# Delta-rule block: the output moved into the inversion loop, the first block elimination split between GpSimd and VectorE

## The chip, the cores and the metric

One core of a Trainium2 chip. The metric is the time of one execution in microseconds (us) on the device; of the kernel before, three runs gave 1356.37, 1361.63 and 1361.77, median 1361.63. The engines are called PE (TensorE), DVE (VectorE), ACT (ScalarE), POOL (GpSimd) and SP (SyncE, which here only issues DMAs).

## The reference, cut to what matters

Two layers of two attentions and a feed-forward part each, on x of 2048 rows of 128. The change touches one of the parts, a gated delta rule with 8 batches of 256 rows, 4 heads, keys of 32 and values of 64 (after a norm, projections, a short convolution and the norms of q and k):

```python
def _step(S, inp):
    q_t, k_t, v_t, g_t, b_t = inp
    S = S * jnp.exp(g_t)[..., None, None]
    v_eff = (v_t - jnp.einsum('bhk,bhkv->bhv', k_t, S)) * b_t[..., None]
    S = S + k_t[..., None] * v_eff[..., None, :]
    o_t = jnp.einsum('bhk,bhkv->bhv', q_t, S)
    return (S, o_t)
...
o = o * jax.lax.rsqrt(jnp.mean(o * o, -1, keepdims=True) + EPS) * norm_w
o = o * g_out * jax.nn.sigmoid(g_out)
return x + o.reshape(B, T, DV) @ Wo
```

## The kernel before

Eight stages follow each other, each made of blocks; a block has one instruction list per engine and ends with a barrier of all engines. The delta rule is stage 6, and its last three blocks matter here. All its tensors are float32 with 128 rows of the batch on the partitions: 16 tiles, two for each of the 8 sequences.

`delta_decay_block` (L1712) ends with the decay rates and, on DVE, with v times beta for all tiles at once (L1824); POOL makes k times beta (`kb`, L1767).

`delta_rule_block` (L1827) works on chunks of 128 rows, so that the recurrence becomes the inverse of a lower triangular matrix 128x128 per tile and head. It has three phases.

1. Decay stage, tile by tile (n = 0 to 15). PE turns q, k and kb (`turn`), ACT copies them (`keep_turned`), PE multiplies (`products_of`), DVE makes the decay matrix with a scan over a row that was broadcast by DMA (`scan(n + 2)`, L2161) and multiplies it in (`decay(n)`, L2169 and L2170: `LT` and `AT`). SP stores each `LT` to DRAM (`lt_planes`, L1942), loads the next broadcast row (`load_spread`, L1927), and after every second tile loads the 32x32 diagonal blocks of that sequence (L1949), one block per partition. Three broadcast rows are in flight at a time.
2. Block elimination on POOL: the 32x32 blocks are inverted row by row, two batches of four sequences each, 128 blocks on 128 partitions. Each of 31 rows is a product (L1979) and a subtraction (L1981), and each instruction waits for the one before it; a last copy (L1982) turns the blocks. SP stores both forms (L1957) into `inverse_planes` and, for each sequence, loads `lower`, `M` and `MT` (L1933, L1935) into a ring of three (`load_inverse`). The second batch uses the same buffers and waits until the first is stored.
3. The loop over steps, written by hand for each engine: in step s PE works on the inversion of sequence s (`below` and `gain`, two levels, 32 to 64 to 128) and between these pieces on the solution of sequence s-1 (`solve`, `output`, `read_state`) and on the rest of s-2. ACT copies PE's results to SBUF (`keep_below`, `keep_solved`), DVE adds the gains and keeps the state and the output (`add_gain`, `state`, `right_side`, `output`). Nothing is queued out of order: a wait holds all that stands behind it on its engine.

`delta_output_block` (L2230) then takes the output of all 16 tiles: squares on ACT, sums on DVE, times gate on POOL, root, reciprocal and two more operations, the multiply by the inverse root on DVE, then for each pair of tiles four transposes (L2279), a copy (L2263), eight matmuls as the profile counts them (four products, each a pair, L2289) and the sum onto x (L2314).

## Time and profile before

| | |
|---|---|
| time of the profiled execution | 1361.59 us |
| its span on the core | 1359.9 us |
| median of three runs | 1361.63 us |
| PE busy | 924.0 us (68%) |
| DVE busy | 750.6 us (55%) |
| ACT busy | 493.8 us (36%) |
| POOL busy | 433.0 us (32%) |
| delta rule block | first instruction at 1022.90, last ends at 1237.58 us |
| output block | first instruction at 1238.68; next block at 1266.15 us |

The profile is one execution. Times in the rows count from the start of the span. The sum of the busy times is far above the span, as several engines work at a time; so no engine's total says what a part of the kernel costs, and the stage in question has to be looked at by itself.

### The profile page before, as it was taken

The page shows a single profiled execution, that of the slowest core. Times are in us where ns is not written, and L with a number is a line of the kernel's source. Part 1 is how long each engine was busy: PE and PEld are TensorE (multiplying, and loading weights), DVE is VectorE, ACT ScalarE, POOL GpSimd, SP SyncE. Part 2 cuts the span into 40 slices and gives each one's busy share as a digit, 9 for nine tenths or more (in the row PEclk, how much of TensorE's full clock was granted, in tenths as well). Part 3 has the DMA queues.
Part 4 walks back from the last instruction along what each step waited for, and adds up shares of the span by engine and source line. Part 5 has one row for each costly group of instructions (what it writes and reads, how often), then busy time and mean ns, then how long its engine had stood idle before and what let it go on. Part 6 is the DMA issues. An engine that isn't in the chain of part 4 may idle for free. (4 is left out here: it accounts for less than half of the span.)

```text
span 1359.9 us, 18369 instructions
## 1 busy us (share of the span) xinstructions
PE 924.0 (68%) x5933; PEld 731.1 (54%) x5933; DVE 750.6 (55%) x1933; ACT 493.8 (36%) x1189; POOL 433.0 (32%) x547
## 2 busy tenths in 40 slices
PE   3179999972956898898459473663805329994275
PEld 3137777861744676676437362442404229994254
DVE  6824333234446776674534747886987503235786
ACT  2144554510421667667224133331831001112232
POOL 3313222313633232231156202433040866002343
PEclk8669999975987999999669677786955559995698
DMA  2099900010110000000111100000006474510000
GB/s 70 1 307 116 118 7 1 1 32 21 45 57 1 1 1 1 1 1 1 32 49 46 43 1 1 1 1 0 1 1 156 123 167 84 153 32 0 0 8 24
DMA packets 102828, 58.01 MB, mean 43 GB/s; under 512 B 30224, under 2 KB 95888, under 8 KB 102608
## 3 DMA queue, kind: packets, MB, share of 16 engines
q1 hardware_dynamic: 99792, 50.81, 17.9%
q0 software_dynamic: 2944, 6.04, 1.8%
q8 instruction: 50, 0.82, 0.3%
q14 instruction: 42, 0.34, 0.1%
HBM read 35.89 MB, written 20.94 MB: 42 GB/s over the span
## 5 line engine op out<-in xcount | busy, mean ns | idle before, releaser
L1218 POOL TENSOR_TENSOR at_qkT<-at_part 128x512 f32<-128x512 f32 x48 | 61.0, 1270 | 144.1 <-DVE at_part L1285 144.1
L824 POOL TENSOR_SCALAR_AFFINE_SELECT cha_pr<-cha_pr 128x256 f32<-128x256 f32 x128 | 51.6, 411 | 149.9 <-ACT cha_pr L976 149.9
L1313 DVE TENSOR_REDUCE at_negm<-at_ps_s 128x1 f32<-128x256 f32 (+1 forms) x144 | 45.8, 360 | 80.0 <-PE at_ps_s L1164 73.9
L1022 DVE RECIPROCAL cha_rden<-cha_ps_o 128x4 f32<-128x4 f32 x64 | 11.7, 183 | 141.4 <-PE cha_ps_o L892 141.4
L1243 ACT ACTIVATE at_pr<-at_ps_s,at_negm 128x256 f32<-128x256 f32 (+1 forms) x144 | 60.3, 424 | 81.0 <-DVE at_negm L1313 58.2
L976 ACT ACTIVATE cha_pr<-cha_ps_s 128x384 f32<-128x384 f32 x128 | 58.7, 488 | 36.2 <-PE cha_ps_s L874 36.2
L1160 PE MATMUL at_ps_s<-at_qkT 128*128 128x256 f32 (+1 forms) x288 | 68.6, 349 | 0.0
L427 POOL DMA_INDIRECT moe_xs<-x_rows,m_source x46 | 44.3, 964 | 60.9 <-POOLq L69 47.5
L1187 PE MATMUL at_ps_o<-at_V,at_prT 128*128 128x128 f32 x448 | 61.7, 275 | 0.0
L2015 PE MATMUL dlr_ps_g<-dlr_inverse,dlr_lower 128*128 128x128 f32 x256 | 35.5, 296 | 35.7 <-DMA dlr_inverse<-inverse_planes 35.7
L518 ACT ACTIVATE moe_h<-moe_hb 128x512 f32<-128x512 f32 x46 | 29.0, 630 | 82.7 <-DVE moe_hb L549 82.7
L436 POOL DMA_INDIRECT y_rows<-moe_ys,m_target x46 | 45.1, 980 | 41.5 <-DVE moe_ys L553 36.0
L1254 ACT ACTIVATE at_pr<-at_pr,at_inv 128x256 f32<-128x256 f32 (+1 forms) x144 | 58.1, 458 | 0.1
L549 DVE TENSOR_TENSOR moe_hb<-moe_ps_h,early_b 128x512 f32<-128x512 f32 x46 | 31.8, 692 | 45.9 <-PE moe_ps_h L471 45.9
L1135 PE MATMUL at_ps_q<-all_xnT,early_w_qk 128*128 128x256 f32 x192 | 53.3, 408 | 4.6 <-DVE at_part L1285 4.6
L890 PE MATMUL cha_ps_o<-cha_V,cha_pr 128*128 128x128 f32 x256 | 55.0, 297 | 2.0 <-DVE cha_o L1023 2.0
L1187 PEld LDWEIGHTS at_ps_o<-at_V,at_prT 128*128 128x128 f32 x448 | 55.7, 192 | 0.1
L1146 PE MATMUL at_ps_v<-at_w_vo,all_xnT 128*128 128x512 f32 (+1 forms) x96 | 43.3, 535 | 18.3 <-ACT at_V L1228 10.7
L471 PE MATMUL moe_ps_h<-early_W,moe_xsT 128*128 x92 | 53.7, 673 | 2.0 <-DVE moe_xsT L543 1.7
L2015 PEld LDWEIGHTS dlr_ps_g<-dlr_inverse,dlr_lower 128*128 128x128 f32 x256 | 33.8, 209 | 36.6 <-issue 35.8
L2123 ACT ACTIVATE dl_q<-dlr_ps_g 32x128 f32<-32x128 f32 (+1 forms) x48 | 14.7, 306 | 104.4 <-PE dlr_ps_g L2015 104.2
L890 PEld LDWEIGHTS cha_ps_o<-cha_V,cha_pr 128*128 128x128 f32 x256 | 41.1, 194 | 17.3 <-issue 16.0
(427 smaller groups left out, 2698.5 us busy)
## 6 DMA issues: line engine op xcount, KB each, us to landing
inverse_planes<-all_zeros SPq DMA_DIRECT2D x1, 8256.0 KB, 76.5
dlr_inverse<-inverse_planes SPq DMA_DIRECT2D x32, 256.0 KB, 4.1
dlr_spread<-decay_rows SPq DMA_DIRECT2D x16, 256.0 KB, 3.9
lt_planes<-all_xnT SPq DMA_DIRECT2D x16, 256.0 KB, 2.5
dlr_lower<-lt_planes SPq DMA_DIRECT2D x16, 256.0 KB, 3.4
early_W<-in_L_ffn_W SPq DMA_DIRECT2D x1, 2048.0 KB, 10.7
early_b<-in_L_ffn_b SPq DMA_DIRECT2D x1, 2048.0 KB, 15.2
x_rows<-all_xn SPq DMA_DIRECT2D x8, 256.0 KB, 2.3
```

The lines of the kernel that those rows point to most:

```text
L471: nc.tensor.matmul(ps_h[:, j % 2, :], lhsT=xsT[:, j // GROUP % 2, j % GROUP * P:(j % GROUP + 1) * P], rhs=g.W1[:, bass.ds(expert[j] * F_, ...
L824: nc.gpsimd.affine_select(out=diag, in_=diag, compare_op=ALU.is_ge, fill=0.0, base=0, pattern=[[0, 2], [1, P]], channel_multiplier=-1).the ...
L890: nc.tensor.matmul(out[:, 0], lhsT=p[:, 0:P], rhs=v[:, 0], start=True, stop=True)
L976: nc.scalar.activation(pr[:, i % SR, :], ps_s[:, i % GR, 0:T + P], ACT.Exp).then_inc(expd, 1)
L1135: ins = nc.tensor.matmul(ps_q[:, i % 2, u % 2 * T:(u % 2 + 1) * T], lhsT=w.qk[:, u * D:(u + 1) * D], rhs=g.xnT[:, b * T:(b + 1) * T], star ...
L1160: ins = nc.tensor.matmul(out, lhsT=qkT[:, b % NBUF, h, j * P:(j + 1) * P], rhs=qkT[:, b % NBUF, k, 0:out.shape[1]], start=True, stop=not c ...
L1187: ins = nc.tensor.matmul(summed_into(i, j), lhsT=prT[:, i % 2, m * P:(m + 1) * P], rhs=V[:, b % NBUF, k, h * D:(h + 1) * D], start=(h == 0 ...
L1218: nc.gpsimd.tensor_tensor(qkT[:, b % NBUF, 2 * c:2 * c + u, :].rearrange("p u t -> p (u t)"), part[:, i % 2, 0, 0:u * T], part[:, i % 2, 1 ...
L1243: ins = nc.scalar.activation(pr[:, i % SOFT, span(j)], ps_s[:, i % 2, span(j)], ACT.Exp, bias=negm[:, i % SOFT, j:j + 1], accum_out=total[ ...
L1254: ins = nc.scalar.activation(pr[:, k, span(j)], pr[:, k, span(j)], ACT.Copy, scale=inv[:, k, j:j + 1])
L1313: ins = nc.vector.tensor_reduce(negm[:, k, j:j + 1], ps_s[:, i % 2, span(j)], AX, ALU.max, negate=True)
L2015: ins = nc.tensor.matmul(ps_x[:, c, h * P:(h + 1) * P], lhsT=lower[:, q % RING, c, h, :], rhs=M(q, c)[:, h, :], start=True, stop=True)
```

## The change

- The multiply of v by beta leaves DVE in the decay block; ACT does it in the decay stage, four operations per tile (one per head) behind `keep_turned(n)`. PE's first `solve` waits for all of them.
- The first batch's elimination is split by columns: POOL does columns 0 to 3 (`LEFT`), DVE columns 4 to 31, each with its own scratch. DVE does it after `decay(10)` and `scan(12)` (`MIDWAY` = 10), with tiles 11 to 15 still to come. The second batch stays on POOL alone.
- The first batch's `M` blocks are stored by SP before its work for tile 11, its `MT` blocks by ACT behind its work for tile 12. `lower` of the first three sequences is loaded by SP behind tile 9. After the decay stage SP loads `M` and ACT loads `MT` of sequences 0 to 2. For later sequences SP loads `lower` of both tiles first, then `M`, then `MT`.
- The output block is gone. Its work is done in the loop for one sequence at a time, with two tiles of PSUM of its own (`ps_h`, `ps_y`) and the dead `kb` as SBUF: squares, mean and gate one step behind the rest of the output, transposes and product another step behind. The loop has 11 steps instead of 10. The multiply of the output by the gate moves from POOL to DVE.

```diff
-            dve.wait_ge(beta_ready, 1)
-            vh = d.v[:].rearrange("p n (h v) -> p (n h) v", v=HV_)
-            link(nc.vector.tensor_tensor(vh, vh, d.beta[:].rearrange("p n h -> p (n h)").unsqueeze(2).to_broadcast([P, NH, HV_]), ALU.mult))
...
+        LEFT = 4
+        MIDWAY = 2 * BATCH + 2
+        outer = s.sb("outer", [NB, (BS - LEFT) * LEFT + (BS - LEFT) * (BS - LEFT) // 4])
+        outer_left, outer_right = outer, outer[:, (BS - LEFT) * LEFT:]
...
+        spare = d.kb[:].rearrange("p n k -> p (n k)")
+        square = spare[:, 0:2 * VC].rearrange("p (h v) -> p h v", v=HV_)
+        oT = spare[:, 2 * VC:2 * VC + 4 * P]
+        w_o = spare[:, 2 * VC + 4 * P:2 * VC + 4 * P + 2 * D]
+        mean, root, inv, newton = (s.sb(name, [P, 2 * DH_]) for name in ("mean", "root", "inv", "newton"))
...
+        ps_h = s.ps("ps_h", [P, 512])
+        ps_y = s.ps("ps_y", [P, 512])
...
+        def eliminate(link, engine, b, scratch, first, end):
+
+            for row in range(first, BS - 1):
+                last = min(row + 1, end)
+                below, wide = BS - 1 - row, last - first
+                factor = block_LT[:, b, row, row + 1:].unsqueeze(2).to_broadcast([NB, below, wide])
+                final = block_M[:, row, first:last].unsqueeze(1).to_broadcast([NB, below, wide])
+                product = scratch[:, 0:below * wide].rearrange("p (t j) -> p t j", j=wide)
+                link(engine.tensor_tensor(product, factor, final, ALU.mult))
+                rows = block_M[:, row + 1:, first:last]
+                link(engine.tensor_tensor(rows, rows, product, ALU.subtract))
+            return engine.tensor_copy(block_MT[:, first:end, :], block_M[:, :, first:end].rearrange("p t s -> p s t"))
...
+            def load_lower(p):
                 for c in range(2):
                     if p >= RING:
                         sp.wait_ge(u_made, 2 * (p - RING) + c + 1)
                     sp.dma_start(lower[:, p % RING, c], planes(g.lt_planes, lt_plane(p, c), DH_)).then_inc(inverse_in[p % RING][c], 16)
-                    for k, to in enumerate((M(p, c), MT(p, c))):
-                        sp.dma_start(to, planes(g.inverse_planes, inverse_plane(p, k, c), DH_)).then_inc(inverse_in[p % RING][c], 16)
+
+            def load_inverse(p, k):
+                to = MT if k else M
+                for c in range(2):
+                    sp.dma_start(to(p, c), planes(g.inverse_planes, inverse_plane(p, k, c), DH_)).then_inc(inverse_in[p % RING][c], 16)
+
+            def blocks_away(p, k):
+                at = p % BATCH * SB
+                blocks = block_MT if k else block_M
+                sp.dma_start(diagonals(g.inverse_planes, inverse_plane(p, k, 0), 2 * DH_), blocks[at:at + SB]).then_inc(blocks_out[p], 16)
 
             for n in range(SPREADS):
                 load_spread(n)
             for n in range(2 * SEQS):
                 p, c = divmod(n, 2)
+                if n == MIDWAY + 1:
+                    sp.wait_ge(g.inverse_cleared, 16)
+                    sp.wait_ge(left_ready, 1)
+                    sp.wait_ge(right_ready, 1)
+                    for k in range(BATCH):
+                        blocks_away(k, 0)
                 sp.wait_ge(decayed, 2 * n + 1)
                 sp.dma_start(planes(g.lt_planes, lt_plane(p, c), DH_), LT[:, n % LTS]).then_inc(lt_out[n], 16)
...
-            sp.wait_ge(g.inverse_cleared, 16)
-            for b in range(BATCHES):
-                mine = range(b * BATCH, (b + 1) * BATCH)
-                sp.wait_ge(blocks_ready, b + 1)
...
+                    if p == BATCH:
+                        for early in range(RING):
+                            load_lower(early)
+            for p in range(BATCH):
+                if p >= RING:
+                    load_lower(p)
+                sp.wait_ge(blocks_out[p], 32)
+                load_inverse(p, 0)
+                if p >= RING:
+                    load_inverse(p, 1)
+            sp.wait_ge(left_ready, 2)
+            for p in range(BATCH, SEQS):
+                blocks_away(p, 0)
+                blocks_away(p, 1)
+            for p in range(BATCH, SEQS):
+                load_lower(p)
+                sp.wait_ge(blocks_out[p], 32)
+                load_inverse(p, 0)
+                load_inverse(p, 1)
...
+                pool.wait_ge(identity_made, b + 1)
                 pool.wait_ge(blocks_in[b], 16 * BATCH)
...
+                eliminate(link, nc.gpsimd, b, outer_left, 0, BS if b else LEFT).then_inc(left_ready, 1)
...
+                if n == 0:
+                    pe.wait_ge(v_scaled, 2 * SEQS)
...
+            def turn_out(r):
+
+                pe.wait_ge(gated, r + 1)
+                if r:
+                    pe.wait_ge(out_stored, r)
+                for c in range(4):
+                    ins = nc.tensor.transpose(ps_h[:, c * P:(c + 1) * P], d.gate[:, 2 * r + c // 2, c % 2 * P:(c % 2 + 1) * P], g.ident[:])
+                ins.then_inc(out_turned, 1)
+
+            def project(r):
+
+                pe.wait_ge(out_stored, r + 1)
+                if r:
+                    pe.wait_ge(added, r)
+                else:
+                    pe.wait_ge(weighted, 1)
+                for j in range(2):
+                    for c in range(2):
+                        ins = nc.tensor.matmul(ps_y[:, j * D:(j + 1) * D], lhsT=oT[:, (2 * j + c) * P:(2 * j + c + 1) * P],
+                                               rhs=w_o[:, c * D:(c + 1) * D], start=(c == 0), stop=(c == 1))
+                ins.then_inc(out_made, 1)
...
+            for step in range(SEQS + 3):
+                q, r, last, out = step, step - 1, step - 2, step - 3
...
                 if finish:
                     output(r, 0)
+                if out >= 0:
+                    turn_out(out)
                 if invert:
                     below(q, FIRST + 1, 0)
                     below(q, FIRST + 1, 1)
                 if finish:
                     read_state(r)
+                if out >= 0:
+                    project(out)
...
+            def scale_values(n):
+                for h in range(DH_):
+                    part = d.v[:, n, h * HV_:(h + 1) * HV_]
+                    ins = nc.scalar.activation(part, part, ACT.Copy, scale=d.beta[:, n, h:h + 1])
+                ins.then_inc(v_scaled, 1)
+
             for n in range(2 * SEQS):
                 keep_turned(n)
-            for step in range(SEQS + 1):
-                q, r = step, step - 1
-                invert, finish = q < SEQS, r >= 0
+                scale_values(n)
+                if n == MIDWAY + 2:
+                    act.wait_ge(g.inverse_cleared, 16)
+                    act.wait_ge(left_ready, 1)
+                    act.wait_ge(right_ready, 1)
+                    for p in range(BATCH):
+                        nc.scalar.dma_start(diagonals(g.inverse_planes, inverse_plane(p, 1, 0), 2 * DH_),
+                                            block_MT[p * SB:(p + 1) * SB]).then_inc(blocks_out[p], 16)
+            for p in range(RING):
+                act.wait_ge(blocks_out[p], 32)
+                for c in range(2):
+                    nc.scalar.dma_start(MT(p, c), planes(g.inverse_planes, inverse_plane(p, 1, c), DH_)).then_inc(inverse_in[p % RING][c], 16)
+            for step in range(SEQS + 3):
+                q, r, last, out = step, step - 1, step - 2, step - 3
+                invert, finish = q < SEQS, 0 <= r < SEQS
                 if invert:
                     keep_below(q, FIRST, 0)
                     keep_below(q, FIRST, 1)
                 if finish:
                     keep_solved(r, 0)
+                if 0 <= last < SEQS:
+                    act.wait_ge(o_ready, 2 * last + 2)
+                    nc.scalar.activation(square.rearrange("p h v -> p (h v)"), d.o[:, 2 * last:2 * last + 2, :].rearrange("p n v -> p (n v)"),
+                                         ACT.Square).then_inc(squared, 1)
+                if out >= 0:
+                    act.wait_ge(out_turned, out + 1)
+                    nc.scalar.activation(oT, ps_h[:], ACT.Copy).then_inc(out_stored, 1)
                 if invert:
                     keep_below(q, FIRST + 1, 0)
                     keep_below(q, FIRST + 1, 1)
+                if 0 <= last < SEQS:
+                    act.wait_ge(mean_ready, last + 1)
+                    nc.scalar.activation(root[:], mean[:], ACT.Sqrt).then_inc(root_ready, 1)
                 if finish:
                     keep_solved(r, 1)
 
...
+            def mean_square(r):
+                dve.wait_ge(squared, r + 1)
+                link(nc.vector.tensor_reduce(mean[:], square, AX, ALU.add))
+                nc.vector.tensor_scalar(mean[:], mean[:], 1.0 / HV_, EPS, ALU.mult, ALU.add).then_inc(mean_ready, 1)
+
+            def gate_output(r):
+                gate = d.gate[:, 2 * r:2 * r + 2, :].rearrange("p n (h v) -> p (n h) v", v=HV_)
+                link(nc.vector.tensor_tensor(gate, gate, d.o[:, 2 * r:2 * r + 2, :].rearrange("p n (h v) -> p (n h) v", v=HV_), ALU.mult))
+                dve.wait_ge(root_ready, r + 1)
+                rsqrt_refined(link, nc, inv[:], root[:], mean[:], newton[:])
+                nc.vector.tensor_tensor(gate, gate, inv[:].unsqueeze(2).to_broadcast([P, 2 * DH_, HV_]), ALU.mult).then_inc(gated, 1)
+
+            def add_output(r):
+                dve.wait_ge(out_made, r + 1)
+                x = g.x[:, 2 * r:2 * r + 2, :]
+                nc.vector.tensor_tensor(x, ps_y[:, 0:2 * D].rearrange("p (n d) -> p n d", n=2), x, ALU.add).then_inc(added, 1)
+
...
             for n in range(2 * SEQS):
                 decay(n)
                 if n + 2 < 2 * SEQS:
                     scan(n + 2)
+                if n == MIDWAY:
+                    dve.wait_ge(identity_made, 1)
+                    dve.wait_ge(blocks_in[0], 16 * BATCH)
+                    eliminate(link, nc.vector, 0, outer_right, LEFT, BS).then_inc(right_ready, 1)
             dve.wait_ge(turned, 2 * SEQS)
             nc.vector.memset(X, 0.0).then_inc(x_zeroed, 1)
+            nc.vector.tensor_scalar(w_o, d.w_o[:].rearrange("p c e -> p (c e)"), d.norm_w[:], None, ALU.mult).then_inc(weighted, 1)
+            for step in range(SEQS + 3):
+                q, r, last, out = step, step - 1, step - 2, step - 3
...
+                if 0 <= last < SEQS:
                     output(last)
                 if invert:
                     add_gain(q, FIRST, 0)
...
                 if finish:
                     state(r)
                     right_side(r)
+                if 0 <= last < SEQS:
+                    mean_square(last)
                 if invert:
                     add_gain(q, FIRST + 1, 0)
                     add_gain(q, FIRST + 1, 1)
-
+                if out >= 0:
+                    add_output(out)
+                if 0 <= last < SEQS:
+                    gate_output(last)
...
-        delta_output_block(nc, g, d)
```

## Rows read from the trace of the kernel before

**Rows 1.** Busy time by stage: decay stage, the gap behind it, the loop

```profile
core 0: us, PE busy (x) PEld busy (x) DVE busy (x) ACT busy (x) POOL busy (x), PEclk, DMA share, GB/s
...
1022.90:1079.70 56.80, 32.89 (x304) 23.67 (x304) 42.59 (x57) 7.86 (x16) 22.85 (x33) 0.50 0.65 165
...
1079.70:1111.60 31.90, 0.00 (x0) 0.03 (x1) 0.00 (x1) 0.00 (x0) 21.18 (x40) 0.50 0.42 78
...
1111.60:1223.14 111.54, 111.37 (x890) 110.00 (x891) 33.02 (x72) 19.68 (x61) 32.62 (x59) 0.93 0.42 112
```

**Rows 2.** Order of time around the end of the decay block (start, length)

```profile
1013.57 3.75 POOL L1767 TENSOR_TENSOR dl_kb<-dl_k,dl_beta 128x2048 f32<-128x2048 f32 x1
...
1014.49 7.12 DVE L1824 TENSOR_TENSOR dl_v<-dl_v,dl_beta 128x4096 f32<-128x4096 f32 x1
```

**Rows 3.** Order of time of POOL, DVE and SP's queue in the decay stage and elimination

```profile
1056.72 0.78 POOL L1979 TENSOR_TENSOR dlr_outer<-dlr_block_LT,all_xn 128x31 f32<-128x31 f32 x1 [31.43 <-DMA dlr_block_LT<-lt_planes]
...
1059.16 1.37 DVE L2161 TENSOR_TENSOR_SCAN dlr_DT<-dlr_spread,all_d_ident 128x512 f32<-128x512 f32 x1 [0.51 <-DMA dlr_spread<-decay_rows]
...
1059.53 1.17 POOL L1979 TENSOR_TENSOR dlr_outer<-dlr_block_LT,all_xn 128x112 f32<-128x112 f32 x1
...
1062.21 1.22 DVE L2161 TENSOR_TENSOR_SCAN dlr_DT<-dlr_spread,all_d_ident 128x512 f32<-128x512 f32 x1 [0.30 <-DMA dlr_spread<-decay_rows]
...
1076.27 0.69 DVE L2169 TENSOR_TENSOR all_xnT<-dlr_ps_g,dlr_DT 128x512 f32<-128x512 f32 x1 [1.35 <-issue]
...
1079.14 0.62 POOL L1979 TENSOR_TENSOR dlr_outer<-dlr_block_LT,all_xn 128x256 f32<-128x256 f32 x1
...
1079.35 0.33 SPq L1949 DMA_DIRECT2D dlr_block_LT<-lt_planes  x1
...
1079.84 0.73 POOL L1981 TENSOR_TENSOR all_xn<-all_xn,dlr_outer 128x256 f32<-128x256 f32 x1
...
1098.09 1.90 POOL L1982 COPY all_xn<-all_xn 128x1024 f32<-128x1024 f32 x1
...
1112.37 0.37 POOL L1979 TENSOR_TENSOR dlr_outer<-dlr_block_LT,all_xn 128x112 f32<-128x112 f32 x1
```

**Rows 4.** Groups by line (count, busy us, mean ns), and one chain on DVE in order of time

```profile
L75 DVE TENSOR_TENSOR dlo_newton<-dlo_inv 128x64 f32<-128x64 f32 x1 | 0.2, 226 | 0.0
...
L2309 DVE TENSOR_TENSOR dl_gate<-dl_gate,dlo_inv 128x1024 f32<-128x1024 f32 x4 | 4.6, 1220 | 0.0
...
L1752 ACT ACTIVATE dl_beta<-dl_logits 128x64 f32<-128x64 f32 x1 | 0.3, 256 | 0.0
...
L2263 ACT ACTIVATE dlo_oT<-dlo_ps_t 128x512 f32<-128x512 f32 x7 | 4.2, 598 | 9.8 <-PE dlo_ps_t L2279 9.8
...
995.87 1.52 DVE L1798 SCALAR_TENSOR_TENSOR dld_poly<-dld_poly,dld_r 128x64 f32<-128x64 f32 x6
```

**Rows 5.** Stores of the blocks, PE's first product of the loop, and landing times

```profile
1100.06 4.90 SPq L1957 DMA_DIRECT2D inverse_planes<-all_xn  x8
...
1111.61 2.04 PE L2015 MATMUL dlr_ps_g<-dlr_inverse,dlr_lower 128*128 128x128 f32 x8 [35.51 <-DMA dlr_inverse<-inverse_planes]
...
DMA to landing us min/median/max: 2.1/3.7/5.3
...
dlr_spread<-decay_rows SPq DMA_DIRECT2D x16, 256.0 KB, 3.9
```

**Rows 6.** One step of the loop by engine, and PE's last product of the rule

```profile
1142.10:1155.90 13.80, 13.80 (x121) 13.65 (x120) 4.50 (x10) 2.60 (x8) 5.80 (x12) 1.00 0.80 140
...
1235.08 1.97 PE L2058 MATMUL dlr_ps_t<-dlr_U,dlr_AT 128*128 128x64 f32 x8 [0.47 <-ACT dlr_U L2129]
```

**Rows 7.** Order of time in the output block and at the next block's start

```profile
1258.91 1.06 PE L2289 MATMUL dlo_ps_y<-dlo_w_o,dlo_oT 128*128 128x128 f32 x8
...
1260.24 1.06 PE L2289 MATMUL dlo_ps_y<-dlo_w_o,dlo_oT 128*128 128x128 f32 x8
...
1266.15 0.87 DVE L180 BATCH_NORM_STATS2 ffln_stats<-all_x 128x6 f32<-128x128 f32 x4 [0.78 <-PEq L69]
```

118 lines of the change are left out of this document (8 added, 110 removed).

## The prediction

> **What bounds the kernel now.** I read the busy time by stage first, then the order of time of each engine in the rule block, then the groups by line for prices. After 1022.9 us the rule block first makes the decayed products (until 1079.7), then waits with PE, DVE and ACT all at zero while POOL alone works for 31.9 us, then runs the inversion loop with PE busy in 111.37 of 111.54 us [rows 1]. The idle stretch is the first batch of the block elimination on POOL (31 rows, each a product and a subtraction that wait for each other, from 1056.72 to 1100.0), the eight stores of its blocks and the six loads per sequence behind them [rows 3, 5]; PE starts at 1111.61, released by the load of the inverse [rows 5]. In the loop the bound is PE's own issue: one sequence is 13.80 us, all PE, at a granted clock of 1.00 (the 2.4 GHz level), with DVE busy 4.50 and ACT 2.60 us [rows 6]. Behind the loop comes the output block, a chain through all engines, from PE's last product of the rule (1235.08 + 1.97 = 1237.05) to the next block at 1266.15: 29.1 us [rows 6, 7]. DVE's multiply of v by beta holds the end of the decay block: it takes 7.12 us, while POOL is done 4.3 us earlier [rows 2].
>
> **The rule that prices the split.** POOL and DVE get in each other's way. DVE's multiply of 4096 elements should take 0.16 + 4096 x 1.04 ns = 4.4 us by the slope between 64 elements (226 ns) and 1024 (1220 ns) [rows 4]; it took 7.12, and the missing 2.7 us are the time until POOL's instruction ends (1013.57 + 3.75 = 1017.32) less 0.14 [rows 2]. A POOL product of 112 elements took 1.17 us behind a scan on DVE instead of 0.37 [rows 3], and ended 0.17 us after that scan. So each waits for the other, but only with its streaming part (elements times slope); the fixed start-up of 0.14 us (DVE) or 0.19 (POOL) runs on beside it. I read the lock as one on the stream, not on the whole instruction. By the lock on the stream the sum is 1342, by one on whole instructions 1353 (rival A).
>
> The Trainium skill (SBUF — State Buffer, "Who interferes with whom") says that whoever issues first gets the shared port pair for the whole instruction and the other blocks fully. That rule speaks against this split; taken at its word it is rival A.
>
> **Part 1, multiply by beta moved to ACT.** 64 ACT operations of 128x64 at 0.26 us [rows 4], four per tile, behind each copy of the turned q, k, kb. They are covered: 16.4 us more on an engine busy 7.86 of 56.8 us [rows 1]. Without that cover they would cost 1.0 us a tile. The decay block now ends with POOL at 1017.32 instead of DVE at 1021.61: the rule block starts **4.3 us** earlier. POOL is late next.
>
> **Part 2, first elimination.** A batch has the sum over 31 rows of (31-row)(row+1) = 5456 elements per partition, each once in a product and once in a subtraction. POOL keeps columns 0 to 3: 1802 elements, 62 instructions. DVE gets 3654 elements, 54 instructions. DVE alone: a dependent instruction of 64 elements is repeated every 0.26 us ((1.52 - 0.23)/5 [rows 4]), so 54 x 0.195 + 7308 x 1.04 ns = 18.1 us, and 1.1 for the transposed copy of 896 elements (0.16 + 896 x 1.04 ns; at POOL's rate for such a copy, 1.90 per 1024 [rows 3], 1.7). POOL alone: 0.27 us fixed with its gap of 0.08, slopes 1.7 and 2.1 ns (256 elements, 0.62 and 0.73 [rows 3]): 62 x 0.27 + 1802 x 3.8 ns = 23.6 us. POOL starts when its four block loads are in, 1056.72 - 4.3 = 1052.4; DVE starts behind scan(12), which ended at 1062.21 + 1.22 = 1063.43 [rows 3], so at 1059.1. Contention: POOL streams 6.8 of its 23 us, so some 3 in 10 of DVE's 54 instructions meet one and lose about 0.06: 1 us. POOL loses two scans of 0.9 and 1.5 us to DVE. Both are done at E = **1079.5** (without contention 1078.3; with whole instructions excluded, rival A). Before, POOL had it at 1098.09 + 1.90 = 1100.0.
>
> But DVE has stopped for 20 us in the middle of the decay stage, so decay(11) to decay(15) come behind E. Before they took 1076.96 (1076.27 + 0.69) - 1063.43 = 13.5 us [rows 3]. Now SP puts four stores of blocks (4.90/8 = 0.61 each [rows 5]) ahead of lt store 11 and the spread for scan(14), and a spread lands 3.9 us after its issue [rows 5]: scan(14) starts at about E + 7.4, scan(15) at E + 11.0, decay(15)'s first half ends at E + 15.8. So the displaced tail costs 2.3 us more than before. The six loads of `lower` are issued at tile 9, under the elimination, when SP owes DVE nothing for 20 us; were the cover gone they would cost their 3 us of issue. ACT's four stores of the transposed blocks go out at E; its queue then has copy 13 and the products wait for decay(12) anyway. No row shows a store issued by ACT: lower bound SP's issue of 0.33 [rows 3], upper double SP's 0.61, and I take 0.61, as both send the same kind; at either end it is off the path.
>
> Then SP: last lt store, wait, block load 2.4 us after the decay (1079.35 - 1076.96 [rows 3]), 0.4 to the next issue, and only the two loads of M, since lower and MT were sent ahead; landing 3.7 us, the median of the inverse's loads [rows 5]. PE starts at E + 15.8 + 2.8 + 3.7 + 0.2 = E + 22.5 = 1102.0, instead of 1111.6: **9.6 us** earlier, the 4.3 included. Bounds: 1.6 us less or more by the fastest and slowest landing (2.1 and 5.3), and 2 more if the spreads queue behind ACT's stores. The X memset stays hidden in the same wait.
>
> The second batch still runs on POOL alone, but its last block load now comes at about E + 22 = 1102; with at most the 43.3 us that the first batch took before (1056.72 to 1100.0) and 6 of stores and landing it is home by 1151, and sequence 4 is asked for at 1102 + 4 x 13.8 = 1157 at the earliest: covered by 6 us. SP's loads for sequence p now wait for both solves of p-3, and still have a whole step.
>
> **Part 3, output in the loop.** Per sequence PE gets 4 transposes and 8 matmuls; at full clock the pair repeats every 1260.24 - 1258.91 = 1.33 us [rows 7]. Steps 3 to 7 are bound by PE: 5 x 1.33 = **+6.65 us**. In step 8 PE waits for ACT and DVE at every turn of the chain (0.47 us before the last product, at the lower clock level [rows 6]): turn_out falls in one such gap, and project, up to 1.97 us there, overruns another. Bounds 0 and 1.5, I take 0.6, as the gap for rhs is the longer kind (a product, two DVE operations).
>
> DVE gets per step a reduce and two multiplies of 512 elements (0.69 each by the slope above), a scale (0.17), four tiny operations (0.9) and the add (0.42): 3.6 us, so 8.1 of 15.1. Placed in order behind the last gains of a step, gate_output ends 2.4 us into the next step; output(last), next in DVE's queue, is asked for at 2.9, the first gain at 5.6, and PE's turn_out wants the result at 8.5. ACT gets 1.5 us beside its 2.60. So both are covered by PE; were that cover gone, mean_square's 0.9 us would sit ahead of the last gains and add up to 0.9 a step.
>
> **Part 4, the output block goes.** From PE's end at 1237.05: DVE output 0.5, ACT square 0.7, ACT oT(6) 0.6 (512 elements: 598 ns [rows 4]), project(6) 1.97 at the lower clock level (eight matmuls 1.97 [rows 6]), add 0.5, multiply 0.7, four small operations 0.9, multiply 0.7, transposes 1.2, oT 0.75, project(7) 2.0, add 0.5: 11.0 us, and 0.78 to the next block [rows 7] = 11.8, with step 8's 0.6 12.4. Against 29.1: **-16.7**.
>
> **Sum.** 1361.59 (the profiled execution; span 1359.9; median 1361.63, so the same) - 9.6 + 6.65 - 16.7 = **1342**.
>
> **Rivals.**
> A, the two eliminations exclude each other for whole instructions. Then the 16.2 us that DVE is busy (54 x 0.16 + 7308 x 1.04 ns), the 14 that POOL still has to be busy at 1059.1 and the handovers add up: 31 us from 1059.1, E = 1090.5, loop start 1113. It gives 1353. For: the 2.7 us lost by the multiply [rows 2]. Against: the 0.14 us that it did not lose, and the 112-element product that ended 0.17 us after the scan, too soon for a start from zero (0.37).
> B, the output in the loop costs double, because each step meets one wait (gate_output is only 0.5 us ahead of output(last), and small DVE operations may be longer than priced): 1.33 more for each of 5 steps, 1349. For: the slim margin. Against: PE wants DVE's output(last) only at 7.1 us into the step, so a slip of 4 us is still covered.
> C, the elimination buys nothing: DVE's 20 us and the late tail cancel it, PE starts at 1111.6 less 4.3: 1347. For: every microsecond by which DVE is slower at narrow blocks than my slope moves the start. Against: it takes an E 5 us later than the sum, and no row shows that.
> D, slower: waits inside the loop cost PE its clock. The loop runs at 1.00; behind it, where PE waits between short groups, eight matmuls take 1.97 us [rows 6], against 1.06 at the full level [rows 7]. If turn_out or project made PE wait in every step, steps 3 to 7 would run at the lower level, 5 x 15.1 = 75 us more: 1417; it passes 1361 once more than one and a quarter steps do. For it: three more waits in PE's queue. Against: each has over 0.5 us of lead, and PE has no gap in the loop.
>
> **How the numbers follow.** A change under 0.5% (6.8 us) can hardly be told from none here. My forecast 0.66, A 0.15, B 0.08, C 0.06, D 0.05. The forecast lies between 1335 and 1349: E's bounds -1.2/+3, landing -2/+3, tail +-2, decay stage +-2. A reaches 1354.5 with its own errors; the range 1335 to 1356 leaves out D and the worst of the rest. Faster by over 0.5% (below 1354.8): nearly all of the forecast, B and C, half of A: 0.84. Same: 0.11. Slower: D, 0.05.
>
> **What would show it.** The rule block starts near 1018.6; the last instruction of either elimination ends near 1079.5 (near 1090: A; DVE's instructions stretched to POOL's length); PE's first product of the loop at 1102; each loop step 13.8, from the fourth on 15.1 us, at a clock of 1.00; from PE's last product of the rule to the next block 12 us. A start of the loop behind 1108, a step over 16 us or an end chain over 15 us would prove the step wrong.

## The result and the profile after

The kernel after takes 1344.76 us, median of 5 executions (1343.6 to 1348.93), against 1360.65 of the kernel before on the same chip: ratio 0.990, 95% interval 0.988 to 0.993. The profiled execution is the one at 1344.76 us (span 1343.0). The forecast was 1342, in a range from 1335 to 1356. The total came out close, but that is luck: one large term was far off (the loop hardly starts earlier than before), and a gain that nobody had forecast made up for it.

Everything ahead of the change stands 0.97 us later in this profile (DVE's L1811 starts at 1008.69 instead of 1007.72). Times "after R" below are counted from that instruction, in each profile its own.

The busy time by stage (columns as in [rows 1]): the decay tiles up to the end of the elimination, the rest up to the loop, the loop's first step, the other steps.

```profile
1023.87:1080.70 56.83, 22.75 (x209) 16.19 (x209) 47.47 (x96) 15.12 (x54) 21.55 (x63) 0.50 0.56 142
1080.70:1111.50 30.80, 6.62 (x70) 4.86 (x70) 13.00 (x18) 4.09 (x15) 2.93 (x5) 0.50 0.76 171
1111.50:1122.00 10.50, 10.45 (x81) 10.45 (x81) 1.81 (x3) 1.83 (x6) 9.01 (x20) 0.86 0.38 114
1122.00:1237.10 115.10, 113.60 (x938) 110.71 (x937) 55.38 (x137) 28.79 (x79) 24.12 (x42) 0.97 0.30 79
```

The gap of 31.9 us with three engines at zero [rows 1] is now a stretch of 30.8 us in which DVE works 13.0. The elimination itself, DVE and POOL in order of time (DVE's start, then a product under contention, and the same shape at the end, where POOL's pieces are tiny):

```profile
1060.75 0.27 DVE L1937 TENSOR_TENSOR dlr_outer<-dlr_block_LT,all_xn 128x27 f32<-128x27 f32 x1
...
1062.92 0.44 DVE L1937 TENSOR_TENSOR dlr_outer<-dlr_block_LT,all_xn 128x96 f32<-128x96 f32 x1
...
1078.49 0.26 DVE L1937 TENSOR_TENSOR dlr_outer<-dlr_block_LT,all_xn 128x96 f32<-128x96 f32 x1
...
1079.73 0.39 POOL L1940 COPY all_xn<-all_xn 128x128 f32<-128x128 f32 x1
1080.66 0.92 DVE L1940 COPY all_xn<-all_xn 128x896 f32<-128x896 f32 x1
```

Both are done at 1081.58. That is 1080.6 on the clock of the prediction (0.97 us less), against 1079.5 forecast. Then comes what went wrong. This is DVE's and SP's order of time behind it (a "spread" is one of the broadcast rows that a scan needs):

```profile
1081.67 3.73 SPq L1964 DMA_DIRECT2D inverse_planes<-all_xn  x4
...
1085.45 1.38 SPq L1977 DMA_DIRECT2D lt_planes<-all_xnT  x1
...
1086.88 1.95 SPq L1948 DMA_DIRECT2D dlr_spread<-decay_rows  x1
...
1091.78 2.28 SPq L1948 DMA_DIRECT2D dlr_spread<-decay_rows  x1
...
1094.04 1.22 DVE L2252 TENSOR_TENSOR_SCAN dlr_DT<-dlr_spread,all_d_ident 128x512 f32<-128x512 f32 x1 [8.22 <-DMA dlr_spread<-decay_rows]
...
1100.68 1.23 DVE L2252 TENSOR_TENSOR_SCAN dlr_DT<-dlr_spread,all_d_ident 128x512 f32<-128x512 f32 x1 [4.23 <-DMA dlr_spread<-decay_rows]
...
1104.64 0.69 DVE L2260 TENSOR_TENSOR all_xnT<-dlr_ps_g,dlr_DT 128x512 f32<-128x512 f32 x1 [1.36 <-issue]
```

DVE waits 8.22 and 4.23 us for two spreads. The DMA part of the profile for 1081.6 to 1111.5 (KB each, median us from issue to landing) says why:

```profile
dlr_inverse<-inverse_planes ACTq DMA_DIRECT2D x6, 256.0 KB, 7.2
...
inverse_planes<-all_xn SPq DMA_DIRECT2D x4, 128.0 KB, 4.2
inverse_planes<-all_xn ACTq DMA_DIRECT2D x4, 128.0 KB, 4.7
dlr_spread<-decay_rows SPq DMA_DIRECT2D x2, 256.0 KB, 8.0
```

A spread lands 8.0 us after its issue (7.1 and 8.9) instead of 3.9 [rows 5], while eight stores and six MT loads on two queues are under way; e2 below shows what the MT loads alone have to do with it. PE's start of the loop, and two pieces of its first step with the clock:

```profile
1111.55 3.39 PE L2050 MATMUL dlr_ps_g<-dlr_inverse,dlr_lower 128*128 128x128 f32 x16 [7.08 <-DMA dlr_inverse<-inverse_planes]
...
1121.98 2.00 PE L2050 MATMUL dlr_ps_g<-dlr_inverse,dlr_lower 128*128 128x128 f32 x16
```

```profile
1111.50:1114.80 3.30, 3.25 (x17) 3.28 (x18) 0.00 (x0) 0.54 (x2) 2.75 (x8) 0.56 1.02 301
1114.80:1118.00 3.20, 3.20 (x32) 3.20 (x30) 0.69 (x1) 0.54 (x2) 2.73 (x7) 1.00 0.21 63
1134.89:1148.69 13.80, 13.80 (x120) 13.65 (x120) 4.92 (x10) 4.40 (x10) 12.01 (x24) 1.00 0.33 97
1163.82:1178.96 15.14, 15.14 (x133) 14.94 (x132) 7.60 (x21) 3.92 (x11) 0.00 (x0) 1.00 0.37 107
1178.96:1194.09 15.13, 15.13 (x132) 14.93 (x132) 7.58 (x21) 3.92 (x11) 0.00 (x0) 1.00 0.37 106
```

The loop starts 102.9 us after R; before, it was 103.9 [rows 5]. But the first step, from there to the next step's first product, takes 10.4 us where the kernel before took 16.7 (1111.61 to 1128.32): the clock is at its higher level from 1114.8 on. The last three lines are a step without and two with the output: 13.80 and 15.14, all PE, clock 1.00. The end, PE's and DVE's order of time:

```profile
1235.96 1.11 PE L2095 MATMUL dlr_ps_t<-dlr_U,dlr_AT 128*128 128x64 f32 x8 [0.48 <-ACT dlr_U L2192]
1237.94 0.66 PE L2117 MATMUL dlr_ps_h<-all_ident,dl_gate 128*128 128x128 f32 x4 [0.87 <-DVE dl_gate L2307]
...
1243.26 0.66 PE L2117 MATMUL dlr_ps_h<-all_ident,dl_gate 128*128 128x128 f32 x4 [2.68 <-DVE dl_gate L2307]
1244.60 2.08 PE L2129 MATMUL dlr_ps_y<-dl_kb 128*128 128x128 f32 x8 [0.69 <-ACT dl_kb L2228]
...
1248.34 0.87 DVE L180 BATCH_NORM_STATS2 ffln_stats<-all_x 128x6 f32<-128x128 f32 x4 [1.20 <-PEq L69]
```

From PE's last product of the rule (1237.07) to the next block it is 11.3 us, instead of 29.1 [rows 6, 7].

So the two spans differ by 16.9 us, made up of: +0.97 ahead of the change, -1.0 in the start of the loop, -6.3 in its first step, +6.4 in the other steps (115.09 against 108.73), -17.8 behind it, and +0.9 in the blocks that follow.

### The profile page after: what moved, and what is told of

Read it like the earlier page. It is cut to its first block and busy times, and to the rows that moved or that the text cites. A ratio compares the mean times of both kernels' runs of the same rounds, so it can differ in the third digit from the quotient of the medians.

```text
span 1343.0 us, 18522 instructions
## 1 busy us (share of the span) xinstructions
PE 917.5 (68%) x5933; PEld 724.0 (54%) x5933; DVE 769.3 (57%) x2038; ACT 509.4 (38%) x1264; POOL 406.5 (30%) x543
## 5 line engine op out<-in xcount | busy, mean ns | idle before, releaser
L890 PE MATMUL cha_ps_o<-cha_V,cha_pr 128*128 128x128 f32 x256 | 55.0, 297 | 2.0 <-DVE cha_o L1023 2.0
L209 POOL TENSOR_TENSOR ffln_rstd<-ffln_var_eps,all_neg_half 128x4 f32<-128x4 f32 x8 | 8.2, 1030 | 158.5 <-DVE ffln_var_eps L188 158.5
L1146 PE MATMUL at_ps_v<-at_w_vo,all_xnT 128*128 128x512 f32 (+1 forms) x96 | 43.3, 535 | 18.2 <-ACT at_V L1228 10.7
L891 PE MATMUL cha_ps_o<-cha_V,cha_pr 128*128 128x128 f32 x256 | 50.3, 279 | 0.0
L892 PE MATMUL cha_ps_o<-cha_V,cha_pr 128*128 128x128 f32 x256 | 50.1, 278 | 0.0
## 6 DMA issues: line engine op xcount, KB each, us to landing
inverse_planes<-all_zeros SPq DMA_DIRECT2D x1, 8256.0 KB, 73.1
early_W<-in_L_ffn_W SPq DMA_DIRECT2D x1, 2048.0 KB, 10.8
```

The lines of the kernel that those rows point to most:

```text
L890: nc.tensor.matmul(out[:, 0], lhsT=p[:, 0:P], rhs=v[:, 0], start=True, stop=True)
L891: nc.tensor.matmul(out[:, 1], lhsT=p[:, P:T], rhs=v[:, 0], start=True, stop=False)
L892: nc.tensor.matmul(out[:, 1], lhsT=p[:, T:T + P], rhs=v[:, 1], start=False, stop=True).then_inc(summed, 1)
```

## The experiments

Each was timed beside the kernel before on its chip. "Ratio" is to that, with its 95% interval. The first column of times is the end of the last instruction of the first batch's elimination, the second the start of the loop, both after R; then the pause of PE ahead of the loop and the length of the first step, all from the profiled execution. The last column runs from R to the first instruction of the next block. It holds all that the edits can touch, and none of what lies ahead of R or in the later blocks. R itself lay between 1002.35 (e8) and 1009.23 us (e7), though no kernel here differs ahead of it, and the medians may hold some of that. The column is one execution per kernel, and how far it varies from one to the next isn't known.

| kernel | median us | ratio | batch 1 done | loop starts | PE pause | first step | R to next block |
|---|---|---|---|---|---|---|---|
| before | 1360.65 | 1 | 92.3 | 103.9 | 35.5 | 16.7 | 258.4 |
| after | 1344.76 | 0.990 [0.988, 0.993] | 72.9 | 102.9 | 7.1 | 10.4 | 239.7 |
| e1 five spread buffers | 1338.49 | 0.984 [0.981, 0.987] | 70.2 | 96.5 | 14.7 | 15.0 | 237.3 |
| e2 MT loads later | 1343.51 | 0.989 [0.986, 0.991] | 73.4 | 101.7 | 9.8 | 15.1 | 242.4 |
| e3 no split | 1344.60 | 0.989 [0.986, 0.992] | 89.8 | 100.0 | 29.6 | 15.0 | 240.8 |
| e4 DVE alone | 1348.21 (one) | - | 75.9 | 105.1 | 7.3 | 11.0 | 242.7 |
| e5 before, 24 dummies | 1359.62 | 0.999 [0.997, 1.001] | 92.1 | 102.5 | 2.5 | 16.2 | 255.4 |
| e6 after, 24 dummies | 1342.36 | 0.987 [0.984, 0.990] | 73.1 | 102.0 | 0.2 | 9.3 | 238.8 |
| e7 no output in the loop | 1355.76 | 0.997 [0.995, 0.999] | 73.4 | 102.9 | 7.5 | 10.4 | 251.4 |
| e8 five buffers, early M | 1339.90 | 0.985 [0.982, 0.988] | 70.6 | 88.9 | 6.8 | 10.8 | 238.1 |
| e9 beta alone | 1354.37 | 0.998 [0.995, 1.000] | 88.4 | 99.5 | 35.7 | 15.4 | 251.7 |
| e10 before, 46 dummies | 1357.79 | 1.000 [0.997, 1.002] | 91.9 | 102.8 | 0.7 | 15.4 | 254.9 |
| e11 = e8, batch 2 split in part | 1329.41 | 0.980 [0.976, 0.983] | 69.9 | 88.5 | 6.9 | 10.8 | 225.4 |
| e12 = e8, batch 2 split in full | 1333.91 | 0.982 [0.979, 0.985] | 70.3 | 88.5 | 6.5 | 10.9 | 229.5 |

**e1, are the late spreads the loss?** With five buffers no spread is loaded behind the elimination; the small tiles of the loop move into the spread's memory to make room.

```
-        SPREADS = 3
+        SPREADS = 5
...
-        from_state = s.sb("from_state", [P, 2, VC])
-        U = s.sb("U", [P, 2, VC])
+        from_state, U = (spread[:, k, :].rearrange("p (a v) -> p a v", a=2) for k in range(2))
```

> The changed kernel with five broadcast rows in flight instead of three (the rows for tiles 14 and 15 are asked for before the elimination; their place is made by keeping rhs, U, S and from_state in the same memory). If the late rows are what stretched the decay tail after the elimination (23.7 us from the end of DVE's copy to the end of the last LT, against 15.8 forecast), scan(14) and scan(15) no longer wait, the tail takes 12 to 14 us, and PE's first product of the loop comes 7 to 10 us earlier: time 1335 to 1339 against 1344.8. If something else holds the start (the loads of M and MT themselves, which then compete with fewer others), the start moves by under 3 us and the time stays above 1342.

DVE's order of time has no wait on DMA any more behind the copy, the decay tail ends 83.3 us after R instead of 97.2, and still PE stands 14.7 us waiting for M:

```profile
1079.33 1.23 DVE L2251 TENSOR_TENSOR_SCAN dlr_DT<-dlr_spread,all_d_ident 128x512 f32<-128x512 f32 x1
...
1083.50 1.23 DVE L2251 TENSOR_TENSOR_SCAN dlr_DT<-dlr_spread,all_d_ident 128x512 f32<-128x512 f32 x1
```

```profile
1102.35 3.75 PE L2049 MATMUL dlr_ps_g<-dlr_inverse,dlr_lower 128*128 128x128 f32 x16 [14.71 <-DMA dlr_inverse<-inverse_planes]
```

The start moves 6.3 us (102.9 to 96.5), the first step gives 4.6 back, and the way from R to the next block is 2.4 us shorter. The median falls by 6.3, but in the profiled execution 2.9 of that lie ahead of R, where nothing was changed. The late spreads were a cause of the late start. The next one, M's loads, stands right behind them.

**e2, do the MT loads crowd them out?** ACT sends its MT loads only when the last spread has been scanned.

```
+            act.wait_ge(scanned, 2 * SEQS)
             for p in range(RING):
                 act.wait_ge(blocks_out[p], 32)
```

> The changed kernel with one wait more: ACT issues its six loads of MT only when the last scan is done. Theory 1, the MT loads (1.5 MB on ACT's queue) fill the DMA engines while the two broadcast rows are under way: the rows then land in 4 to 5 us instead of 7 and 9, the decay tail shortens by 5 to 6 us, and part of it is given back as MT lands with M: start 1 to 4 us earlier. Theory 2, it is SP's own queue (four stores and an LT store ahead of the row, 5 us of issue) and the stores' small packets: scan(14) stays at 12.5 us behind the end of the elimination, scan(15) moves by under 2 us, and the start comes later, by up to 4 us, since MT is now the last to land.

The two spreads land 5.0 us after their issue (median) instead of 8.0. DVE's waits shrink from 8.22 and 4.23 to 6.48 and 1.58 us, and the tail ends 3.9 us earlier after R. So the six MT loads were behind most of the late landing and about a third of the waiting. Part of the rest is SP's own issue ahead of the first spread (four stores in 3.73 us and an LT store in 1.38, in the kernel after); what remains was not separated. The loop starts only 1.2 us earlier, the first step is 4.7 us longer, and R to the next block is 2.8 us longer. The medians can't be told apart.

**e3 and e4, what does the split buy?** In e3 POOL has all columns of the first batch and DVE none; in e4 DVE has all and POOL none. The lines are e3's, which also moves the first batch's stores behind the decay stage.

```
-                eliminate(link, nc.gpsimd, b, outer_left, 0, BS if b else LEFT).then_inc(left_ready, 1)
+                eliminate(link, nc.gpsimd, b, outer_left, 0, BS).then_inc(left_ready, 1)
...
-                    eliminate(link, nc.vector, 0, outer_right, LEFT, BS).then_inc(right_ready, 1)
```

> The changed kernel without the split: POOL alone eliminates the first batch behind the decay stage as before, DVE does not stop; the blocks still go out on two queues, lower is still loaded early, and beta and output stay as changed. Theory 1 (the split's gain was eaten by the late decay tail): elimination ends near 1098, blocks and two loads of 5 us each behind it, PE starts at 1108 to 1112, as with the split (1111.55), and the time lies within 3 us of the changed kernel; so the early start of PE is nowhere near the 9.6 us forecast and not the split's doing. Theory 2 (the split carries the gain, the rest of the start chain is as slow as before): PE starts at 1117 or later and the time is 6 us or more above the changed kernel.

> The changed kernel with all columns of the first batch on DVE and none on POOL. It measures DVE's price without POOL beside it: 62 instructions by 0.195 us and 10912 elements by 1.04 ns are 23.4 us, and 0.9 for the copy. If contention with POOL had cost DVE 1 to 2 us in the changed kernel (19.9 us measured for what is 18.1 by the same formula), the formula fits here within 0.5 us. If the slope is wrong for narrow blocks instead, DVE takes 25.5 us or more here too. Time: DVE stops 4.5 us longer, so 3 to 6 us above the changed kernel.

Without the split the elimination is done 16.9 us later (89.8 against 72.9), and yet the loop starts 2.8 us **earlier**: DVE had finished the decay stage long before, and behind POOL's copy there are only stores and loads. The split pulls the elimination forward and pushes the decay tail behind it. Its only gain is the first step (10.4 against 15.0). R to the next block is 1.1 us shorter with the split, and the medians are 1344.6 and 1344.8. DVE alone with all columns is done only 3.0 us later than the two together. Its 62 instructions took 23.3 us (23.4 by the prediction's formula), so the formula's price without a neighbour is right, and the 1.8 us by which DVE's 54 instructions were over 18.1 in the kernel after go with POOL working beside them.

**e5, e6 and e10, the clock of the first step.** Dummies are transposes of the identity on PE ahead of the loop, into a tile that nobody reads. There are 24 in the kernel before (e5), 24 in the kernel after (e6) and 46 in the kernel before (e10). The lines are e6's; in e5 and e10 PE first waits for the stores of the first sequence's blocks.

```
+            for k in range(WARM):
+                nc.tensor.transpose(ps_h[:, 0:P], g.ident[:], g.ident[:])
             for step in range(SEQS + 3):
```

> The kernel before, with 24 transposes of the identity on TensorE (a tile nobody reads) between the last block of the first batch and the loop. In the kernel before TensorE stood idle for 35 us ahead of the loop and its first step took 16.7 us, with a granted clock of 0.50; in the kernel after it stood idle 7 us and the first step took 10.4 us. Clock theory (the granted clock at the loop's start follows from what TensorE did just ahead of it): the first step takes 10.5 to 12 us and the run is 4 to 6 us faster than before. Rival (the first step is short for another reason, such as fewer transfers beside it): first step 16 to 17 us, time within 1 us of before.

> The kernel after, with the same 24 transposes ahead of the loop. Clock theory: the profiled run of after already had its first step at 1.00 of the clock from 3.3 us on, so that at most 1 to 2 us are left there (1342 to 1344), and executions with a late clock vanish: the spread of the times narrows. Rival: no change at all, or 2 us slower, since the transposes stand ahead of the first matmul in the queue.

> The kernel before with 46 dummy transposes in place of 24, so that TensorE has no pause between them and the loop's first matmul. With 24 there was a pause of 2.5 us, the clock fell back to 0.50 and the first step took 18 us. Clock theory: with no pause the first step takes 10.5 to 11.5 us and the run is 4 to 6 us faster than before, about 1355 us. Rival (what the clock does in the loop's first 10 us does not hang on the work directly ahead of it): first step 15 to 18 us, 1360 us.

In e10 the clock does rise under the dummies (first line). It is down again in a stretch of 8 us in which PE has no gap (second line), and later back up (third line). PE had paused 0.65 us ahead of its first eight products and 1.27 behind them, for the two halves of M. In e6 the loop began 0.2 us behind the last dummy and had no further pause in its first step (the two lines of the second view: the dummies, then the first step):

```profile
1104.50:1110.50 6.00, 4.08 (x35) 3.65 (x33) 0.00 (x0) 0.54 (x2) 4.80 (x10) 1.00 1.01 292
1112.00:1120.00 8.00, 8.00 (x39) 8.00 (x39) 1.38 (x2) 0.54 (x2) 6.98 (x14) 0.50 0.98 291
1122.00:1128.00 6.00, 6.00 (x56) 6.00 (x56) 0.85 (x2) 1.77 (x6) 5.32 (x9) 1.00 0.08 22
```

```profile
1104.80:1110.20 5.40, 5.38 (x24) 4.98 (x24) 1.91 (x2) 0.00 (x0) 0.52 (x3) 0.50 0.58 149
1110.40:1119.60 9.20, 9.20 (x80) 9.17 (x80) 1.81 (x3) 1.83 (x6) 7.87 (x18) 0.98 0.42 121
```

Neither e5 nor e10 changed the median, and their first steps are 16.2 (e10's expectation has 18 for it) and 15.4 us instead of the 10.5 to 12 expected: my clock theory failed there. R to the next block is 3.0 and 3.5 us shorter in these two profiles, of which the first step makes 0.5 and 1.3. e6 has the shortest first step, but its median (1342.36, from 1339.75 to 1345.93) can't be told from the kernel after.

**e7, the third part taken back.** The output is a block of its own again; beta and the split stay.

```
         delta_rule_block(nc, g, d)
+        delta_output_block(nc, g, d)
```

> The kernel after without its third part: the output is again a block of its own behind the loop, while beta's scaling and the two elimination engines stay. This gives the third part's price alone. The prediction's terms were +1.33 us in each of five steps and +0.6 in the eighth, and -17.3 us behind the loop, together -10.1 us net: 1344.8 + 10.1 = 1354.9 us, steps of 13.8 us throughout, and the next block 29 us behind the last product. Rival (the third part gives more, as the loop's start gave little): 1358 to 1360 us.

The median is 1355.76 against 1344.76, so the third part is worth 11.0 us, where 10.1 were forecast. By the two ratios, each against the kernel before on its own chip, it is 9.0 us, and by R to the next block 11.8.

**e9, beta alone.** The kernel before with only v's scaling moved to ACT.

```
-            link(nc.vector.tensor_tensor(vh, vh, d.beta[:].rearrange("p n h -> p (n h)").unsqueeze(2).to_broadcast([P, NH, HV_]), ALU.mult))
...
+                scale_values(n)
```

> The kernel before with the first part of the change alone: the 4.21-us multiply by beta leaves DVE and is done on ScalarE in pieces of 64 columns behind each tile's copy. Forecast: -4.3 us (the multiply's 4.21 us and its wait stood ahead of the rule block on the path to the loop), 1355.8 us. Rival (the front of the rule block is bound by something else, or the loop's first product waits for the scaled values): no change, 1360 us. If it gives all 4.3, then the split of the elimination has given nothing net, since the kernel after without its third part was measured at 1355.8 us.

The loop starts at 99.5 after R instead of 103.9: 4.4 us, 4.3 were forecast. Its ratio says 3.4 us, but the interval reaches 1.000, as its executions spread from 1344.95 to 1363.74. (The multiply that goes took 7.12 us in the profile, not 4.21 as the expectation has it; 4.3 of them lie behind POOL's end [rows 2].) Its first step is a slow one, with the clock at 0.50 for 12 us of busy PE:

```profile
1106.00:1118.00 12.00, 11.91 (x54) 11.61 (x55) 1.38 (x2) 1.07 (x4) 10.43 (x21) 0.50 0.99 297
```

Beside e3: the early `lower` loads and the second queue bring little by themselves. From the end of the elimination to the loop it is 10.2 us in e3 and 11.1 in e9, and the loop starts at 100.0 against 99.5.

**e8, M earlier.** e1, and SP issues the M loads of the first two sequences behind LT stores 13 and 14, ahead of its waits for the last stores.

```
+                if n in (13, 14):
+                    sp.wait_ge(blocks_out[n - 13], 32)
+                    load_inverse(n - 13, 0)
```

> The kernel after with five spread buffers and, besides, the M loads of the first two sequences issued by SP behind the LT stores of tiles 13 and 14, ahead of its waits for the last stores. With five buffers alone the loop started 14.7 us after its other conditions, held by M, and its first step took 15.0 us; 1338.5 us in all. Queue theory (those loads were late because SP stood behind the last waits, not because of the DMA): start of the loop 7 to 9 us earlier, 1330 us, and 1326 us if the shorter pause of TensorE also gives a first step of 10.4 us. Rival (the DMA queues are full and M lands no earlier, or the last tiles' stores are pushed back by it): 1336 to 1340 us.

The loop starts 7.7 us earlier than in e1 and its first step is 4.2 shorter, 11.9 us in all. Yet the median is no better (1339.9 against 1338.5), nor is R to the next block (238.1 against 237.3). POOL's order of time for the second batch, and PE's ahead of the fifth step:

```profile
1099.86 0.24 POOL L1936 TENSOR_TENSOR dlr_outer<-dlr_block_LT,all_xn 128x31 f32<-128x31 f32 x1 [16.24 <-DMA dlr_block_LT<-lt_planes]
...
1137.49 1.99 POOL L1939 COPY all_xn<-all_xn 128x1024 f32<-128x1024 f32 x1
```

```profile
1142.98 1.06 PE L2084 MATMUL dlr_ps_t<-dlr_spread,dlr_inverse 128*128 128x64 f32 x8
...
1152.24 3.78 PE L2053 MATMUL dlr_ps_g<-dlr_inverse,dlr_lower 128*128 128x128 f32 x16 [8.20 <-DMA dlr_inverse<-inverse_planes]
```

PE stands 8.20 us for the second batch's inverse and comes back at the lower clock level (sixteen products in 3.78 us, where they take 2.0 at 1.00). The fourth step is 8.4 us longer than in e1 and the fifth 2.0 longer. The other 2.3 us go behind the start of the eighth step, and no run shows why. POOL's second batch (39.6 us from first product to the copy's end) plus 12.8 us of stores and loads is the bound as soon as the loop starts earlier.

**e11 and e12, the second batch split as well**, with DVE's rows in pieces between its sums of the first three steps. With blocks of 32 rows, e11's pieces covered rows 4 to 14 of DVE's 28 columns and left out rows 15 to 30 (the expectation's 12 columns are an error), so that its inverses are wrong and its time is that of less work. e12 has all rows, POOL 8 columns and DVE 24.

```
-                eliminate(link, nc.gpsimd, b, outer_left, 0, BS if b else LEFT).then_inc(left_ready, 1)
+                eliminate(link, nc.gpsimd, b, outer_left, 0, LEFT2 if b else LEFT).then_inc(left_ready, 1)
...
+                if step in (0, 1, 2):
+                    part_of_right(2 * step)
```

> The run with five spread buffers and early M loads, and the second batch's elimination split between POOL and DVE as well: DVE works off its 12 columns in four pieces inside the loop's first three steps. In the run without it the loop started 11 us earlier than with five buffers alone and gave it back in the fifth step, where TensorE stood from about 1143 to 1154 us for the second batch's inverses. Second-batch theory (POOL's second batch of 40 us is the bound as soon as the loop starts earlier): the pause is gone, 1329 to 1331 us. Rival (DVE's pieces delay its sums in steps 0 to 2 by as much, or the transfers of the second batch are the bound): 1336 to 1340 us.

> Five spread buffers, early M loads, and the second batch's elimination split in full: POOL has the first eight columns, DVE the other 24 with all their 23 rows, in five pieces inside the loop's first three steps (in the run before this one DVE left out rows 15 to 30 of its columns, so that its 1329.4 us is the time with the smaller part of the work). Second-batch theory: POOL's part takes some 30 us in place of 40, DVE's pieces some 17 us in pauses of 1 to 4 us; M and its transpose are there by the fifth step or 1 to 3 us late; 1330 to 1334 us, under the 1338.5 us of five buffers alone. Rival (the pieces hold up DVE's sums, so that TensorE waits in steps 0 to 2 for as long as it stood at the fifth): 1336 to 1340 us.

The wait ahead of the fifth step is gone in both. In e12 the pieces cost PE two waits in the second step, which takes 16.3 us instead of 12.9:

```profile
1116.69 2.05 PE L2056 MATMUL dlr_ps_g<-dlr_inverse,dlr_lower 128*128 128x128 f32 x16 [1.32 <-DVE dlr_inverse L2279]
...
1120.26 0.67 PE L2114 MATMUL dlr_ps_t<-dlr_spread,dlr_T_second 128*128 128x256 f32 x2 [1.52 <-DVE dl_v L2288]
```

DVE's pieces are slow there, because POOL works on wide ones at the same time (0.57 us for 184 elements at 1113.45). The same 108 elements cost DVE, first in this stretch and then behind it, when POOL's pieces are tiny:

```profile
1113.52 0.63 DVE L1937 TENSOR_TENSOR dlr_outer<-dlr_block_LT,all_xn 128x108 f32<-128x108 f32 x1
...
1132.41 0.27 DVE L1937 TENSOR_TENSOR dlr_outer<-dlr_block_LT,all_xn 128x108 f32<-128x108 f32 x1
```

e12 is the fastest full version: 0.982, 10.9 us under the kernel after by the medians and 10.2 from R to the next block. All five of its executions (1328.57 to 1334.21) are under all five of e1 (1335.21 to 1339.48), but they ran on another chip, and the intervals of the two ratios overlap.

## Why the prediction was right, and where it was wrong

**Part 1** held: the block starts 4.3 us earlier (1018.59 on the clock of the prediction, 1018.6 forecast), and in e9, by itself, it brings the loop 4.4 us forward.

**The price of the split** held: DVE's 54 instructions took 19.9 us (forecast 18.1 and 1), POOL took 26.0 from its first product to its copy (23.6 and 2.4 for two scans were forecast), and both are done at 1080.6 instead of 1079.5. Rival A (1090.5) is refuted: a 96-element product took 0.44 us beside a POOL instruction of 0.38 and 0.26 nearly alone, so it lost 0.18 and not POOL's length. The Trainium skill (SBUF — State Buffer, "Who interferes with whom") has the holder of the shared ports block the other for its whole instruction. By that rule the product, issued at 1062.92, would have lost 0.34 us, up to the end of POOL's instruction at 1063.26; the trace differs, and the measurement decides. The price grows with POOL's pieces, though: in e12 the 0.63 us product lost 0.36.

**The step that failed** is the one behind E: "a spread lands 3.9 us after its issue: scan(14) starts at about E + 7.4, scan(15) at E + 11.0, decay(15)'s first half ends at E + 15.8", and with it "PE starts at E + 22.5". The measured times are E + 12.5, E + 19.1 and E + 23.7, and the loop starts at E + 30.0 = 1110.6 instead of 1102.0. That is behind 1108, the prediction's own sign of a wrong step. The first spread was issued at E + 5.3 instead of E + 3.5, as SP's stores ahead of it took longer to issue (3.73 us for four, 2.4 forecast, and 1.38 for the LT store), and it landed 7.1 us later instead of 3.9. I took the landing time from a stage in which one queue was partly busy, and applied it to the 30 us into which the change puts the stores and loads of two queues. My "2 more if the spreads queue behind ACT's stores" was far too small a bound; 7.9 us were lost up to the end of the tail. e1 shows the cause (without the late spreads the tail ends 83.3 us after R instead of 97.2), e2 that MT's loads are part of it. So the 9.6 us became 1.0. e9 and e3 say it more sharply: beta alone brings the start 4.4 us forward, and the split takes 2.8 to 3.4 of them back (102.9 against 100.0 and 99.5). Rival C, the elimination buys nothing, came nearest in its result with a start at 1107.3. But the start was 3.3 us later still, and not by its mechanism, since the elimination ended only 1.1 us late.

**What made up for it** I had not forecast: the loop's first step is 6.3 us shorter. The prediction had counted the start of the loop alone and taken that step as it was, at the lower clock level. It put the change of this term at nothing, without a reason.

**A cover was wrong too**, unseen in the result: "covered by 6 us". It allowed 6 us for stores and landing, where e8 took 12.8, and 27.6 us for the first two steps, which took 23.3 in the kernel after. The second batch's shorter time on POOL (38.7 us, against 43.3 allowed) made up for part of that. In e6 sequence 4 is asked for 1.9 us earlier after R than in the kernel after, the second batch starts 0.8 us earlier, and PE waits 0.73 us. So the cover in the kernel after is, as an estimate from these, under 1 us. The prediction had the second batch and the loop start together, at 1102, and they did start within 0.9 us of each other. In e8 the loop starts 8.7 us ahead of the second batch (1091.21 and 1099.86), and so PE has to stand.

**Part 3** held: +1.33 in each of steps 3 to 7, and -0.3 in the others together, where +0.6 was taken for step 8. **Part 4** held: 11.3 us against 11.8. e7 has the two together at 11.0 us by the medians, against 10.1. Rivals B and D are refuted: no step is over 15.14 us, and in steps 3 to 7 the clock is 1.00.

The total of 1342 was 2.8 us from the result because a term 8.6 us too large met one of 6.3 that I had left out. That the two nearly cancelled was luck.

## What to carry to other kernels

Splitting work over an engine that has its own work in that stage moves the latter behind it: count the displaced work's transfers too, with landing times for the load that the change itself makes. Before shortening one stage of a pipeline, work out the next stage's deadline from the same clock (here the second batch), since an earlier start buys nothing past it. If the start hardly moves where two changes are joined, run each alone: beta's 4.4 us were hidden by the split's loss. And read a gain of a few us in its own stage beside the median: in e1 the median said 6.3 and the stage 2.4.

## What was unexpected of the hardware

The first step's length goes with what PE did ahead of it. In the six profiles without dummies in which PE had paused 6.5 to 7.5 us, it took 10.4 to 11.0 us; in the five with a pause of 9.8 to 35.7 us it took 15.0 to 16.7, as the clock stayed at the lower level for most of it though PE had no gap. Dummies right up to the first product gave 9.3 us (e6), but with two pauses behind them 15.4 (e10: 0.65 and 1.27 us) and 16.2 (e5: 2.50 and 0.91). An obvious rival is the transfers beside the step (DMA share 0.98 in e10's slow stretch, 0.42 in e6). Two other profiles speak against it. The first line is from e1's slow first step, the second from e8's fast one (the last three numbers are clock, DMA share and GB/s):

```profile
1108.00:1116.00 8.00, 8.00 (x43) 8.00 (x43) 1.38 (x2) 0.53 (x2) 7.14 (x12) 0.56 0.00 0
```

```profile
1092.00:1100.00 8.00, 8.00 (x60) 7.97 (x60) 1.38 (x2) 1.46 (x5) 0.14 (x1) 0.82 0.72 185
```

The clock stays low with no transfer under way and rises with many. That the pauses decide is so far only a pattern in the profiles, one execution each; no run here varies a pause by itself.

Landing times under load, as medians: 256 KB took 7.2 us (six MT loads) and 8.0 us (two spreads) with two queues busy, 5.0 us (the same spreads) with the MT loads held back (e2), and 3.9 with SP's queue alone [rows 5].
